# Second channel attention: where the shared PSUM bank is read, and how many columns the sorting products keep

**Profiler page.** One profiled execution on the slowest core, in us unless ns is written; L12 is line 12 of the kernel. 1 busy time (PEld: TensorE's weight loads), 2 busy tenths in 40 slices (PEclk: granted clock), 3 DMA queues, 4 the chain that ended last, 5 costly groups with the idle time before them and its releaser, 6 DMA issues. The chain is left out here.

```text
span 3535.3 us, 95956 instructions
## 1 busy us (share of the span) xinstructions
PE 3266.9 (92%) x37316; PEld 2280.4 (65%) x37316; DVE 2351.9 (67%) x4366; ACT 1945.1 (55%) x5229; POOL 2083.9 (59%) x3086
## 2 busy tenths in 40 slices
PE   9999699897899999999999999999998688689996
PEld 6777466565577777777777777777776355356665
DVE  5555266434687888777787888777876588444443
ACT  1111155422576677666776677666775377545555
POOL 3333388642566666666666666666665367657774
PEclk9999799998899999999999999999999699899998
DMA  2000455100211111111111111111111456366655
GB/s 84 13 13 6 112 134 123 43 1 11 66 53 52 52 51 49 51 50 44 50 53 52 52 51 49 51 50 44 50 38 33 93 150 169 109 217 210 211 183 229
DMA packets 223130, 278.60 MB, mean 79 GB/s; under 512 B 58549, under 2 KB 186873, under 8 KB 216281
## 3 DMA queue, kind: packets, MB, share of 16 engines
q1 hardware_dynamic: 203340, 237.24, 23.7%
q0 software_dynamic: 18432, 34.96, 2.8%
q10 hardware_dynamic: 908, 0.27, 0.1%
HBM read 162.13 MB, written 125.83 MB: 81 GB/s over the span
## 5 line engine op out<-in xcount | busy, mean ns | idle before, releaser
L2215 PE MATMUL head_ring<-gd_xT,head_w 128*128 128x512 f32 x1024 | 508.2, 619 | 8.9 <-DMA head_w<-gd_w 5.4
L1547 POOL DMA_INDIRECT ytok<-exp_arena,exp_cur x256 | 251.1, 981 | 117.8 <-issue 72.1
L2543 DVE TENSOR_TENSOR head_Xs<-head_bx,head_join 128x512 bf16<-128x512 f32 x320 | 219.9, 687 | 81.5 <-PE head_bx L2257 81.5
L2215 PEld LDWEIGHTS head_ring<-gd_xT,head_w 128*128 128x128 f32 x1024 | 175.2, 191 | 147.8 <-issue 134.8
L2508 DVE SCALAR_TENSOR_TENSOR head_cb_V<-head_ring,head_taps,head_cb_V 128x504 f32<-128x504 f32 (+2 forms) x384 | 263.1, 726 | 3.3 <-ACT head_cb_V L2370 3.3
L2340 PE MATMUL head_by<-head_wo,head_ogT 128*128 128x256 f32 x1016 | 254.9, 394 | 6.6 <-DVE rows_xc L2576 0.2
L2224 PE MATMUL head_ring<-head_w,gd_xT 128*128 128x256 f32 x1024 | 258.2, 395 | 0.0
L2340 PEld LDWEIGHTS head_by<-head_wo,head_ogT 128*128 128x128 f32 x1016 | 183.6, 190 | 37.0 <-DVE rows_xc L2576 13.6
L2224 PEld LDWEIGHTS head_ring<-head_w,gd_xT 128*128 128x128 f32 x1024 | 185.9, 191 | 32.5 <-issue 0.5
L2415 ACT CAST head_Tt<-head_btt 128x512 bf16<-128x512 f32 x320 | 194.0, 606 | 17.0 <-PE head_btt L2265 15.8
L1111 DVE TENSOR_REDUCE cf_top<-cf_near 128x4 f32<-128x1024 f32 x128 | 155.3, 1219 | 64.7 <-PE cf_near L945 63.0
(11 more groups left out here) (366 smaller groups left out, 9302.8 us busy)
## 6 DMA issues: line engine op xcount, KB each, us to landing
xbuf<-head_blank SPq DMA_DIRECT2D x64, 552.0 KB
exp_arena<-xbuf SPq DMA_DIRECT2D x64, 552.0 KB, 5.2
head_gi<-scan SPq DMA_DIRECT2D x64, 256.0 KB, 4.7
ytok<-head_blank SPq DMA_DIRECT2D x64, 256.0 KB
exp_arena<-ytok SPq DMA_DIRECT2D x14, 1024.0 KB, 12.1
moe_w<-moe_w SPq DMA_DIRECT2D x32, 384.0 KB, 3.2
cb_Q<-qd SPq DMA_DIRECT2D x45, 192.0 KB
cb_K<-kd SPq DMA_DIRECT2D x45, 192.0 KB
```

The lines of the kernel that those rows point to most:

```text
L1547: pool.indirect_dma_start(ytok, bass.IndirectOffsetOnAxis(ap=cur[i % AHEAD][s][:, b:b + 1], axis=0), y[i % RESULTS][s][:, b, :], None, bou ...
L2215: last = pe.matmul(b[:, :], w[:, c, FEAT[what]], xT[:, c, n % UNITS * N:n % UNITS * N + N], start=c == 0, stop=c == DC - 1)
L2543: dve.tensor_tensor((Ti if a == 0 else Xs)[:, :, :], bx[:, :].rearrange("p (q i) -> p q i", i=SEQ), join[:, a, :].unsqueeze(1).broadcast_t ...
```

**Timings so far.**

| what | value |
| --- | --- |
| time, median of 3 | 3530.76 us |
| the profiled execution's own time | 3537.01 us |
| its span in the profile | 3535.3 us |
| mean granted TensorE clock | 0.962 |
| PE busy over the span | 3266.9 us (92%) |
| DVE busy | 2351.9 us (67%) |
| ACT busy | 1945.1 us (55%) |
| POOL busy | 2083.9 us (59%) |
| `sort` transposes, first and last start | 2822.9 to 3068.4 us |

**Task.**

```python
def _L1_xattn_ref(q, k, v, gamma):          # q = x, k = v = ctx, per group of 128 rows
    h, dq, dv = 8, Dq // 8, Dv // 8
    ...
    qk = jnp.einsum('bhdq,bhdl->bhql', qh, kh) * scale
    sm = jax.nn.softmax(qk, axis=-1)
    ret = jnp.einsum('bhql,bhdl->bhdq', sm, vh)
    return gamma * ret.reshape(B, Dv, Lq)
...
x = _layernorm(x + _L1_xattn_ref(x, ctx_2048, ctx_2048, gamma), axis=-1)
x = _layernorm(x + _L1_ffn_ref(x, ...), axis=-1)    # 64 experts, top 8
```

**Patch.** Every reader of `misc` on ScalarE and VectorE that stood one unit behind the step of TensorE that fills the bank is put into the unit of that step, and GpSimd's steps from the norm on move up by one unit with them (`unload`, which reads another bank, stays). ScalarE's `mid` waits for both of TensorE's transposes before its first copy. The `sort` step uses four products with columns of the identity instead of four transposes: of each head's 16 columns it keeps 9, the channels and one denominator, and `ratio` reads them at a stride of 9.

```diff
-    ACT_PLAN = {"cast0": -44, "cast1": -42, "cast2": -40, "mid": 14, "turn": 26, "unload": 50, "apply": 59, "exp": 66}
-    DVE_PLAN = {"ratio": 53, "close": 56, "ntop": 65, "choose": 67, "number": 76}
-    POOL_PLAN = {"sub0": -43, "sub1": -41, "tops": 18, "rstd": 57, **{f"send{k}": 78 + 2 * k for k in range(CHOSEN)}}
-    FLIPPED = 3
+    ACT_PLAN = {"cast0": -44, "cast1": -42, "cast2": -40, "mid": 13, "turn": 25, "unload": 50, "apply": 58, "exp": 65}
+    DVE_PLAN = {"ratio": 52, "close": 55, "ntop": 64, "choose": 66, "number": 75}
+    POOL_PLAN = {"sub0": -43, "sub1": -41, "tops": 18, "rstd": 56, **{f"send{k}": 77 + 2 * k for k in range(CHOSEN)}}
+    FLIPPED, KEPT = 3, H // 2 * (DH + 1)
...
-                                k = (2 * i + a) * P
-                                last = pe.transpose(misc[:, k:k + P], oraw[n % 2][:, a, i * P:i * P + P], ident[:, :])
+                                k = (2 * i + a) * KEPT
+                                last = pe.matmul(misc[:, k:k + KEPT], oraw[n % 2][:, a, i * P:i * P + P],
+                                                 ident[:, :].rearrange("p (h e) -> p h e", e=2 * DH)[:, :, 0:DH + 1], start=True, stop=True)
...
                     elif what == "mid":
+                        if n < TILES:
+                            act.wait_ge(v_filled, since(n + 1))
                         if n >= FLIPPED:
...
                         if n < TILES:
-                            act.wait_ge(v_filled, since(n + 1))
                             act.wait_ge(v_ones, SLOTS)
...
-                        by_head = misc[:, :].rearrange("p (h e) -> p h e", e=2 * DH)
+                        by_head = misc[:, 0:4 * KEPT].rearrange("p (h e) -> p h e", e=DH + 1)
```

**Estimate beforehand.** TensorE was taken to lead the stage; 16 x (1.83 - 0.48) = 21.6 us of gain was cut to 15 us for GpSimd's estimated floor, the rest of the program unchanged: 3516 us, range 3506 to 3530.

**Effect.** Change in run time: -0.34%.

| | before | after |
| --- | --- | --- |
| time, median of 23 runs | 3533.68 us (3524.78 to 3538.97) | 3521.40 us (3510.62 to 3527.70) |
| ratio after / before, 95% interval | | 0.9966 (0.9958 to 0.9974) |
| span of the profiled execution | 3535.3 us | 3521.7 us |
| first to last record of the scores `S` in the stage | 2771.4 to 3037.1 us: 265.7 | 2768.5 to 3026.3 us: 257.8 |

What follows compares the result with a forecast made beforehand.

Steps and rivals of the forecast that it cites:

- TensorE leads, and the waits on the bank are its idle time: Changed stage: TensorE busy 29.39 of 33 us, idle about 1.8 us in each 16.8 us tile, almost exactly its shared-bank waits.
- the four waits: TensorE's waits ahead of four steps on the shared bank: 0.59, 0.22, 0.48 and 0.54 us a tile; most expected to go.
- The narrower sort saves nothing and costs 0.48 us a tile, 7.7 us in all: Sort step on TensorE: eight records instead of four at about 0.12 us each, whether 72 columns are kept or 128.
- The full sum of 21.6 us: Whole stage: 16 tiles times (1.83 us of waits removed less 0.48 us for the new sort), before any cut.
- a floor of GpSimd at 15.4 to 15.8 us a tile: GpSimd's least time a tile: 12.4 us of work, eight sends at 0.30 us of issue (14.8 us), plus short waits.
- the full 1.35: Gain a tile with nothing held back by GpSimd: 1.83 us of removed waits less 0.48 us for the sort.
- The strongest way to the other side: ScalarE and VectorE wait in order for TensorE or GpSimd's rstd; gain lost, sort's 7.7 us stays: 3538 us; slower 0.10.

**Why the result came inside the range around 3516 us, and which steps of the forecast failed.**

**The main cause.** The change is 12.3 us faster (ratio 0.9966, 0.9958 to 0.9974) because TensorE no longer stands ahead of its steps on the shared bank for readers that the plans had put a unit late. Those waits were 17.0 us in a stretch of 148 us and are 0 after; 10.6 us of waits on ScalarE's exponents came in their place. With the moved readers alone, the four transposes kept, the kernel took 3514.4 us, 19 us under the kernel before; with the new sort alone it took 3535.5, no different from before. So the moved readers bring the whole gain and the new sort takes a part of it back.

**TensorE leads, and the waits on the bank are its idle time.** Right. The forecast took 1.83 us of idle time a tile to be the sum of the four waits; all four went. With only two of them removed (1.13 us) a tile fell by 1.00 us, from 16.77 to 15.77.

**The narrower sort saves nothing and costs 0.48 us a tile, 7.7 us in all.** Right, slightly high: 0.44 us a tile and 7.0 us, from the kernel with the transposes put back. (Added alone to the kernel before, where other waits hid a part, the new sort cost 0.28 us a tile.) Eight records of 72 columns follow each other at 0.12 us, as four of 128 did. The Trainium skill, "TensorE: Matmul & The Clock Gate", section "Back-to-back issue gap", says that in a stream of weight loads and products both set the spacing. The trace agrees in kind: eight weight loads take 0.97 us and their products of 72 columns 1.11, where four take 0.42 and their products of 128 columns 0.63.

**The full sum of 21.6 us, cut to 15 for a floor of GpSimd at 15.4 to 15.8 us a tile.** This is the step that failed, though its size came out near. The forecast added GpSimd's work, its issues and short waits as if GpSimd ran beside the others, and took about 1 us a tile of gain. In the tiles in which the casts and subtractions run (eight at 16.38 to 16.48 us in the changed kernel) a tile fell by 0.38 us instead, from 16.77; in tiles 10 and 11 of the 16, without them, it fell by 1.55 and 1.3, about the full 1.35. What GpSimd did was to be late with one result. A send of 0.99 us and the subtractions stood ahead of its steps for the norm (`rstd`, then the shift, which ScalarE's `apply` needs), the shift came 0.38 us after ScalarE had reached apply, and ScalarE, which works its list in order, held the exponents behind it; TensorE then stood 0.94 us, and GpSimd itself stood about 0.49 us twice a tile for ScalarE's casts. With apply put back a unit the kernel took 3513.0 us, 8.4 less than the changed one, and a tile 15.57 instead of 16.39. With GpSimd's subtractions cut to a sixteenth the wait for the shift went too and a tile took 15.90, though that kernel's median of 3519.7 us can't be told from the changed one's. With ScalarE's casts cut to a sixteenth the 0.94 us stayed. So the changed kernel gives back 0.82 us in each of those tiles; by the differences between these kernels' tiles, 0.49 of it goes with the late shift, and 0.33 with apply's own 0.6 us of work in that place. The floor itself is not refuted: the 15.57 us lie inside 15.4 to 15.8, 0.15 above the full sum's 15.42. Whether GpSimd or ScalarE sets them was not tested; TensorE still stood 0.65 us a tile for an exponent there.

**How near the size came is in part luck.** Of the 13.6 us between the two profiles only 6.6 come from the distances between tiles without the clock drop told below, less than half of the 15 forecast. The drop adds 2.5 us, and 4.5 us lie ahead of the first tile's gate exponent and behind the last one's.

**The strongest way to the other side: engines in strict order waiting for GpSimd's late rstd with the next exponent behind them.** It was named as a rival and priced for all four waits and all tiles, 3538 us. It is real, but took 0.8 us of each of eight tiles and not the whole gain. The Trainium skill, "Trainium Architecture — The Big Picture", section "Inside one NeuronCore", says that the engines have instruction streams of their own and meet only through semaphores; the trace shows the price of that, a row of ScalarE with 0.38 us of idle time and the exponents that TensorE waits for behind it.

**What the forecast did not count.** In the kernel before, one of the waits was 1.65 us long, TensorE's granted clock then fell to 0.66 over 5 us, and that tile lasted 2.5 us more. It was so in both profiled kernels in which no reader was moved, and in that tile in none with moved ones. That the wait brought the drop is read from their order; no run tested it, and each kernel was profiled once.

**What the sum of the trace leaves open.** From the first to the last tile's gate exponent the kernel after is 9.1 us shorter: 0.85 in the first interval, 2.9 in the one with the clock drop, 2.5 over the next seven, 3.9 over the next three, and 1.0 lost in the last three. Another 2.7 us of the profile's 13.6 lie ahead of the first of them (the stage's first record came 2.9 us earlier, behind instructions that did not change), and 1.8 behind the last. The stage's first record lay anywhere between 2766.2 and 2774.6 us in the eight kernels profiled, in no order that fits their edits. Why, was not tried.

**What to carry to other kernels.**

In this kernel a reader of a shared buffer belonged into the producer's own slot of the schedule as the producer was the leading engine: two such moves gave back 1.00 of 1.13 us a tile. Ask of each moved step not only what it releases but what it then waits for itself: a step that waits for a slow third engine must not stand ahead of the work that the leading engine needs next. And count instructions, not columns, before narrowing a small product: a cheaper shape in a dearer form cost 0.44 us a tile here.

**What the runs showed of the hardware.**

A wait of TensorE can be followed by a loss longer than itself. In the kernel with only two readers moved, TensorE stood 0.96 and 0.61 us for two DMA transfers, was busy for 3.43 of 5 us, and was then granted 0.50 of its clock, 1.2 GHz, for the next 10 us (windows of this kernel):

```profile
2950.00:2955.00 5.00, 3.43 (x36) 1.96 (x35) 3.47 (x9) 3.00 (x8) 4.02 (x5) 1.00 0.66 178
2955.00:2960.00 5.00, 5.00 (x32) 2.86 (x31) 1.36 (x2) 1.34 (x3) 3.07 (x7) 0.50 0.62 180
2960.00:2965.00 5.00, 5.00 (x32) 2.65 (x29) 4.51 (x12) 3.31 (x8) 2.05 (x2) 0.50 0.80 179
```

The two tiles took 19.13 and 17.53 us instead of 15.77, 5.1 us in all, for waits of 1.6 us. Without them that execution's stage would have been shorter, so the median of 3517.4 us may hold a cost that has nothing to do with its plans; whether the drop comes in every launch is not shown.

An f32 product with 72 columns and a transpose of 128 columns leave records of the same length, 273 ns by the median, and follow each other at the same 0.12 us; only their number differs, two for a product and one for a transpose.
